# Rounding x one iteration later on VectorE, and subtracting two transposed h blocks on VectorE instead of TensorE

## The chip, the cores and the metric

The kernel runs on one core of a Trainium2 chip. The metric is the device time of one execution in microseconds, as the median of several runs. Engines are named as in the profile: PE is TensorE (PEld its weight loads), DVE is VectorE, ACT is ScalarE, POOL is GpSimd, SP is SyncE, which only starts transfers here.

## The reference

The input x has 32 x 512 tokens of 256 values. A linear recurrence layer comes first, then a feed-forward layer whose inputs and weights are rounded to an FP4 grid in blocks of 16; each is followed by a residual and a layer norm. Everything is float32.

```python
u = gelu(x @ W_u.T + b_u) * sigmoid(x @ W_g.T + b_g)
s_t = s_{t-1} @ A.T + (u @ Bm.T)_t ;  y_t = s_t @ Cm.T + D
x = layernorm(x + y)
def fp4_quant_dequant(x):            # per block of 16
    scale = max(max|x| / 6, 1e-12)
    return GRID[searchsorted(MID, |x / scale|)] * sign(x) * scale
gate = q(x) @ q(w_gate).T ; up = q(x) @ q(w_up).T      # 256 -> 704
h = silu(gate) * up
out = layernorm(x + q(h) @ q(w_down).T)                # 704 -> 256
```

## The kernel before

Three blocks follow each other: `scan_block` (projections, the recurrence in 16 pairs of steps, the rounding of the weights), a short `carry_block`, and `tile_block`, from about 490 us of the span to its end. The change is in `tile_block` alone. It works through 128 tiles of 128 tokens each. Every engine has its own instruction stream, written out by hand, with semaphores (`wait_ge`, `then_inc`) between them; the order of the code in `iteration` is the order on the engine. Nothing is scheduled by a tool.

An iteration of the pipeline works on several tiles at once. With `mid` as the tile n whose gate and up products are made, `new` is n+4 (the recurrence's output is added to x), `quant` n+3 (x is normed and its scale found), `rescaled` n+2 (rounded x gets its scale back), `nxt` n+1 (x is transposed), `prev` n-1 (h is scaled and rounded), `old` n-2 (h is transposed and multiplied by w_down), `late` n-3 (the residual is added), `done` n-4 (second norm, store). The loop body holds 8 iterations.

PE multiplies in fp32r, so each operand is split in a high part (`xT_hi`, `hT_hi`) and a low part (`xT_lo`, `hT_lo`, what the high part left out), and three products are summed. The low part of x is made by DVE: PSUM minus `xT_hi` (L1467). The low part of h is made by PE and ACT: PE adds minus one times `hT_hi` onto the transposed h in PSUM (L1320, a 256-column matmul for the last two of six blocks, in bank `HT_B`, then a 512-column one for the first four, in bank `HT_A`), and ACT copies the rest out (L1408, twice).

Rounding to the grid takes three steps: POOL scales x into `x_grid` (L1211), ACT takes the magnitude into PSUM, `x_mag` (L1433), and DVE adds and subtracts a rounding step (L135, by `round_up`, and L1517), which gives `x_q`. POOL then multiplies by the unit (L1193). For h, DVE scales (L1461, by `h_inv` from its reciprocal L1522), ACT takes the magnitude (L1399), DVE rounds (L135 and L150), and POOL multiplies by the unit (L1201 for the last 64 columns, L1205 for all). L135, L145 and L150 are lines of helpers, so x and h share them; the tile names tell which is meant.

The names of the profile are those of the buffers: `x_tok` also holds the small tiles (scales, sums, norm factors) and one of the two h buffers, `x_first` holds the other, and `h_q` also `h_mag`.

POOL's order in an iteration is: L1182 (D onto x, every second one), L1188 (the low part of a state group, in every fourth one, called closing here), L1193, L1201, L1205, L1211, and the norm factors of two layer norms in four small operations, L1222, L1223, L1226 (a power) and L1228. ACT starts every iteration with a wait for L1228 and then runs L1375 (`hT_hi`, last two blocks), L1383 (norm of x), L1389 (`xT_hi`), L1393 (`hT_hi`, first four), L1399, L1402, L1408, L1420 (silu), L1360 (squares), L1433.

Of the kernel before, what the change touches and what calls it, by code (L numbers as in the profile page):

```python
# [18 lines left out]
F32 = mybir.dt.float32  # L19
F32R = mybir.dt.float32r  # L20
ACT = mybir.ActivationFunctionType
ALU = mybir.AluOpType
# [913 lines left out]
def tile_block(nc, allocator, sem, bank, w_pair, r_even, ident, Dbc, A2_hi, A2_lo, CC_hi, CC_lo, x_tok,  # L936
               last_state, guT_hi, guT_lo, wdT_hi, wdT_lo, wd_tail, x_rows, out_rows):
    with ExitStack() as stack:
# [102 lines left out]
        hT_lo_ready = sem("hT_lo_ready")  # L1041
        minus_ready = sem("minus_ready")
# [192 lines left out]
        def _(pe):  # L1235
# [41 lines left out]
            def iteration(m, at):  # L1277
                new, nxt, mid, old = (Tile(m, at, n) for n in (AHEAD, 1, 0, -BEHIND))

                if old.live:  # L1280
                    pe.wait_ge(h_q_ready, old.n + 1)
                    pe.wait_ge(h_tail_ready, old.n + 1)

                    need(pe, hT_lo_ready, 2 * old.n)
                    turn(bank[:, HT_B, 0:P], h_q[:, 4 * P:5 * P], True, False)
                    t_ = turn(bank[:, HT_B, P:2 * P], h_q[:, 5 * P:6 * P], False, not nxt.live)
# [26 lines left out]
                if old.live:  # L1313
                    pe.wait_ge(hT_hi_ready, 2 * old.n + 2)
                    if nxt.live:

                        pe.wait_ge(xT_lo_ready, nxt.n + 1)
                    for b, chunks in ((HT_B, slice(4, KCH)), (HT_A, slice(0, 4))):
                        part = hT_hi[:, chunks, :].rearrange("p c t -> p (c t)")
                        pe.matmul(bank[:, b, 0:part.shape[1]], minus_ident[:, :], part, start=False, stop=True,  # L1320
                                  skip_group_check=True).then_inc(hT_rest, 1)
# [16 lines left out]
                if old.live:  # L1338
                    pe.wait_ge(hT_lo_ready, 2 * old.n + 2)
# [14 lines left out]
        def _(act):  # L1354
# [8 lines left out]
            def iteration(m, at):  # L1363
# [40 lines left out]
                if old.live:  # L1404
                    for n, (b, chunks) in enumerate(((HT_B, slice(4, KCH)), (HT_A, slice(0, 4)))):
                        act.wait_ge(hT_rest, 2 * old.n + n + 1)
                        part = hT_lo[:, chunks, :].rearrange("p c t -> p (c t)")
                        act.activation(part, bank[:, b, 0:part.shape[1]], ACT.Copy).then_inc(hT_lo_ready, 1)  # L1408
# [32 lines left out]
        def _(dve):  # L1441
# [6 lines left out]
            def iteration(m, at):  # L1448

                new, quant, nxt, mid, prev, late = (Tile(m, at, n) for n in (AHEAD, AHEAD - 1, 1, 0, -1, -JOIN))  # L1450
# [7 lines left out]
                if prev.live:  # L1458

                    dve.wait_ge(h_inv_ready, prev.n + 1)  # L1460
                    dve.scalar_tensor_tensor(blocks16(h_of(prev)), blocks16(h_of(prev)), BELOW_ONE, spread(h_inv, P, INNER),  # L1461
                                             ALU.mult, ALU.mult).then_inc(h_scaled, 1)
                if quant.live:
                    dve.wait_ge(x1_ready, quant.n + 1)
                if nxt.live:
                    dve.wait_ge(xT_hi_ready, nxt.n + 1)
                    dve.tensor_tensor(xT_lo[:, nxt.parity], bank[:, HT_B, XT_AT:512].rearrange("p (c t) -> p c t", t=P),  # L1467
                                      xT_hi[:, nxt.parity].bitcast(F32), ALU.subtract).then_inc(xT_lo_ready, 1)
                if quant.live:
# [39 lines left out]
                if quant.live:  # L1509
                    dve.wait_ge(x_mag_ready, quant.n + 1)  # L1510
                    round_up(dve, x_grid, x_mag, x_rounded)
# [3 lines left out]
                if quant.live:  # L1515
                    dve.wait_ge(x_rounded, quant.n + 1)
                    dve.scalar_tensor_tensor(x_q[:, quant.parity, :], x_mag, STEP_MIN, x_grid, ALU.max, ALU.subtract,  # L1517
                                             reverse1=True).then_inc(x_grid_ready, 1)
# [33 lines left out]
```

## Time and profile before

| | |
|---|---|
| Median of 3 runs | 1549.58 us (1548.13 to 1551.3) |
| The profiled execution | 1550.26 us, span 1548.4 us |
| Mean granted clock of TensorE | 0.991 |
| Busy, share of the span | PE 97%, PEld 85%, DVE 78%, ACT 60%, POOL 44% |
| First and last L1201 on POOL (128 of them) | 489.6 and 1534.9 us |

The span is what the rows cover, from the first to the last instruction; the device time lies 1.9 us above it. Busy time is the union of an engine's instructions, and pipelined matmuls overlap, so a PE that is busy for 97% can still have room. The shares mean over both stages; the change lies in the second.

### The profile page before, as it was taken

The numbers are of one execution on the slowest core, as the hardware profiler recorded it, in microseconds if no ns is written. First come the engines' busy times: TensorE is split into PE (matmuls) and PEld (weight loads), VectorE is DVE, ScalarE is ACT, GpSimd is POOL, SyncE is SP. The second block draws the span as 40 slices with busy tenths as digits, with TensorE's granted clock in tenths as the row PEclk, the third lists the DMA queues.
The fourth block names the chain that finished last, engine by engine and source line by source line (L and its number), as shares of the span: only waits on it lengthen the run. The fifth ranks groups of instructions, "written<-read, shape, count | busy, mean of one in ns | idle before, by whom it ended". The sixth has DMA issues, their size and how long they took to land.

```text
span 1548.4 us, 29450 instructions
## 1 busy us (share of the span) xinstructions
PE 1501.2 (97%) x8754; PEld 1317.9 (85%) x8754; DVE 1211.1 (78%) x2785; ACT 924.6 (60%) x2094; POOL 685.1 (44%) x1176
## 2 busy tenths in 40 slices
PE   6999999999978999999999999999999999999997
PEld 5788888888866988988989989989988988989886
DVE  3555666665436998999999999999999999999885
ACT  3333333343424776776776776676777777777765
POOL 1001010110005566566556556555665665665663
PEclk9999999999998999999999999999999999999999
DMA  4011111111000000000000000000000000000000
GB/s 148 28 41 41 41 41 41 43 38 55 14 24 1 21 22 28 26 22 27 24 24 24 24 24 24 24 27 21 24 27 20 24 27 22 22 27 24 25 25 25
DMA packets 48928, 46.69 MB, mean 30 GB/s; under 512 B 4336, under 2 KB 48624, under 8 KB 48880
## 3 DMA queue, kind: packets, MB, share of 16 engines
q1 hardware_dynamic: 48192, 45.96, 9.6%
q8 instruction: 25, 0.41, 0.1%
q10 hardware_dynamic: 688, 0.13, 0.1%
q14 instruction: 23, 0.19, 0.0%
HBM read 29.30 MB, written 16.78 MB: 30 GB/s over the span
## 4 chain that ended last, share of the span: by engine, by line
DVE 28%; POOL 16%; issue 14%; ACT 7%; PE 4%; POOLq 0%; DVEq 0%; ACTq 0%; DMA 0%
DVE h_q L150 6%; POOL h_q L1205 5%; POOL x_grid L1211 4%; DVE xT_lo L1467 3%; DVE x_tok L1470 2%; POOL h_q L1201 2%; POOL x_tok L1226 2%; DVE x_grid L135 2%; DVE x_tok L135 2%; ACT bank L1433 2%; DVE x_first L1461 2%; DVE x_tok L1522 2%; DVE x_tok L1474 2%; PE bank L1248 2%; ACT r_even L1383 2%
## 5 line engine op out<-in xcount | busy, mean ns | idle before, releaser
L1248 PE MATMUL bank<-guT_hi,xT_hi 128*128 128x512 f32 (+1 forms) x768 | 299.5, 390 | 0.0
L1248 PE MATMUL bank<-guT_hi,xT_lo 128*128 128x512 f32 (+1 forms) x768 | 287.8, 375 | 0.0
L1248 PE MATMUL bank<-guT_lo,xT_hi 128*128 128x512 f32 (+1 forms) x768 | 286.6, 373 | 0.0
L1201 POOL TENSOR_TENSOR h_q<-h_q,x_tok 128x64 f32<-128x64 f32 x128 | 37.6, 294 | 368.1 <-DVE h_q L150 368.1
L1344 PE MATMUL bank<-wdT_hi,hT_hi 128*128 128x256 f32 x640 | 180.9, 283 | 2.1 <-ACT hT_lo L1408 2.0
L1205 POOL TENSOR_TENSOR h_q<-h_q,x_tok 128x704 f32<-128x704 f32 x128 | 178.4, 1393 | 10.0
L1344 PE MATMUL bank<-wdT_hi,hT_lo 128*128 128x256 f32 x640 | 181.1, 283 | 0.0
L1344 PE MATMUL bank<-wdT_lo,hT_hi 128*128 128x256 f32 x640 | 180.9, 283 | 0.0
L305 POOL TENSOR_TENSOR r_even<-x_tok,Dbc 128x1024 f32 x14 | 33.8, 2413 | 324.5 <-PE bank L340 324.5
L1248 PEld LDWEIGHTS bank<-guT_lo,xT_hi 128*128 128x128 f32 x768 | 145.4, 189 | 21.7
L1248 PEld LDWEIGHTS bank<-guT_hi,xT_lo 128*128 128x128 f32 x768 | 144.5, 188 | 22.1
L494 ACT ACTIVATE u<-bank,bias_u 128x512 f32<-128x512 f32 x64 | 44.2, 690 | 199.2 <-PE bank L320 199.2
L1248 PEld LDWEIGHTS bank<-guT_hi,xT_hi 128*128 128x128 f32 x768 | 145.2, 189 | 18.2
L594 DVE SCALAR_TENSOR_TENSOR u<-gate,u 128x512 f32<-128x512 f32 x64 | 46.5, 727 | 140.3 <-ACT gate L498 140.3
L1360 ACT ACTIVATE squares<-r_even,x_tok 128x256 bf16 (+1 forms) x248 | 128.3, 517 | 31.6 <-DVE r_even L1494 16.7
L1240 PE MATMUL bank<-ident,h_q 128*128 128x128 f32 x768 | 126.8, 275 | 4.4 <-POOL h_q L1205 4.1
L1375 ACT ACTIVATE hT_hi<-bank 128x256 fp32r<-128x256 f32 x128 | 49.4, 386 | 135.0 <-POOL x_tok L1228 129.3
L1408 ACT ACTIVATE hT_lo<-bank 128x256 fp32r<-128x256 f32 (+1 forms) x256 | 111.7, 491 | 30.6 <-PE bank L1320 30.6
L1344 PEld LDWEIGHTS bank<-wdT_hi,hT_hi 128*128 128x128 f32 x640 | 121.7, 190 | 3.4 <-ACT hT_lo L1408 3.4
L1344 PEld LDWEIGHTS bank<-wdT_hi,hT_lo 128*128 128x128 f32 x640 | 122.3, 191 | 0.0
L1344 PEld LDWEIGHTS bank<-wdT_lo,hT_hi 128*128 128x128 f32 x640 | 121.9, 190 | 0.0
L1433 ACT ACTIVATE bank<-x_grid 128x256 f32<-128x256 f32 x128 | 49.6, 388 | 114.2 <-POOL x_grid L1211 114.1
(207 smaller groups left out, 4410.4 us busy)
## 6 DMA issues: line engine op xcount, KB each, us to landing
out_dram<-r_even SPq DMA_DIRECT2D x124, 128.0 KB, 1.7
x_tok<-in_L_attn_x_dram SPq DMA_DIRECT2D x30, 512.0 KB, 3.6
r_even<-in_L_attn_x_dram SPq DMA_DIRECT2D x60, 128.0 KB, 2.1
r_even<-in_L_attn_x_dram SPq DMA_DIRECT2D x2, 512.0 KB, 5.6
w_all<-in_L_ffn_w_down_dram SPq DMA_DIRECT2D x1, 704.0 KB, 7.7
w_all<-in_L_ffn_w_gate_dram SPq DMA_DIRECT2D x1, 640.0 KB, 5.5
w_all<-in_L_ffn_w_up_dram SPq DMA_DIRECT2D x1, 640.0 KB, 6.6
x_first<-in_L_attn_x_dram SPq DMA_DIRECT2D x4, 128.0 KB, 2.1
```

The source lines that it names most:

```text
L135: dve.scalar_tensor_tensor(grid, mag, STEP_MIN, grid, ALU.max, ALU.add).then_inc(ready, 1)
L150: dve.scalar_tensor_tensor(mag, mag, STEP_MIN, grid, ALU.max, ALU.subtract, reverse1=True).then_inc(ready, 1)
L1201: pool.tensor_tensor(blocks16(h_q[:, INNER:KCH * P]), blocks16(h_mag[:, INNER - KLAST:INNER]), spread(h_unit[:, prev.parity, (INNER - KLAS ...
L1205: pool.tensor_tensor(blocks16(h_mag), blocks16(h_mag), spread(h_unit[:, prev.parity, :], P, INNER), ALU.mult).then_inc(h_q_ready, 1)
L1211: pool.tensor_tensor(blocks16(x_grid), blocks16(row(quant)), spread(x_inv, P, DIM), ALU.mult).then_inc(x_scaled, 1)
L1240: return pe.matmul(out, block, ident[:, :], start=first, stop=last, is_transpose=True)
L1248: mm = pe.matmul(flat[:, a:b], x[:, kh, :], w[:, kh, a:b], start=i == 0, stop=i == len(todo) - 1)
L1344: pe.matmul(bank[:, FFN, 0:DIM], a[:, c, :], w[:, c, :], start=c == 0 and i == 0, stop=False)
L1360: act.activation(squares[:, :], x, ACT.Square, bias=sums[:, now, which:which + 1], scale=-float(DIM), accum_out=var[:, now, which:which + ...
L1375: act.activation(hT_hi[:, 4:KCH, :], bank[:, HT_B, 0:2 * P].rearrange("p (c t) -> p c t", t=P), ACT.Copy).then_inc(hT_hi_ready, 1)
L1408: act.activation(part, bank[:, b, 0:part.shape[1]], ACT.Copy).then_inc(hT_lo_ready, 1)
L1433: act.activation(x_mag, x_grid, ACT.Abs, scale=ROUND).then_inc(x_mag_ready, 1)
```

## The change

DVE's rounding of x (`round_up`, L135, and the subtraction L1517) is taken from the iteration in which x is scaled and put into the next one, behind the scaling of h (L1461) and ahead of the low part of x (L1467). It works on the same tile as before, which is now `rescaled` and no longer `quant`. The low part of the last two blocks of h is no longer made by PE and ACT: PE's 256-column matmul and ACT's 256-wide copy go, and DVE makes one subtraction out of PSUM behind L1467. A new semaphore, `hT_tail_lo_ready`, tells PE of it; `hT_lo_ready` and `hT_rest` now count once per tile.

```diff
@@ PE
-                    need(pe, hT_lo_ready, 2 * old.n)
+                    need(pe, hT_lo_ready, old.n)
+                    need(pe, hT_tail_lo_ready, old.n)
...
                     pe.wait_ge(hT_hi_ready, 2 * old.n + 2)
-                    if nxt.live:
-
-                        pe.wait_ge(xT_lo_ready, nxt.n + 1)
-                    for b, chunks in ((HT_B, slice(4, KCH)), (HT_A, slice(0, 4))):
-                        part = hT_hi[:, chunks, :].rearrange("p c t -> p (c t)")
-                        pe.matmul(bank[:, b, 0:part.shape[1]], minus_ident[:, :], part, start=False, stop=True,
-                                  skip_group_check=True).then_inc(hT_rest, 1)
+                    part = hT_hi[:, 0:4, :].rearrange("p c t -> p (c t)")
+                    pe.matmul(bank[:, HT_A, :], minus_ident[:, :], part, start=False, stop=True,
+                              skip_group_check=True).then_inc(hT_rest, 1)
...
-                    pe.wait_ge(hT_lo_ready, 2 * old.n + 2)
+                    pe.wait_ge(hT_lo_ready, old.n + 1)
+                    pe.wait_ge(hT_tail_lo_ready, old.n + 1)
@@ ACT
-                    for n, (b, chunks) in enumerate(((HT_B, slice(4, KCH)), (HT_A, slice(0, 4)))):
-                        act.wait_ge(hT_rest, 2 * old.n + n + 1)
-                        part = hT_lo[:, chunks, :].rearrange("p c t -> p (c t)")
-                        act.activation(part, bank[:, b, 0:part.shape[1]], ACT.Copy).then_inc(hT_lo_ready, 1)
+                    act.wait_ge(hT_rest, old.n + 1)
+                    part = hT_lo[:, 0:4, :].rearrange("p c t -> p (c t)")
+                    act.activation(part, bank[:, HT_A, :], ACT.Copy).then_inc(hT_lo_ready, 1)
@@ DVE, behind the scaling of h
+                if rescaled.live:
+                    dve.wait_ge(x_mag_ready, rescaled.n + 1)
+                    round_up(dve, x_grid, x_mag, x_rounded)
+                    dve.wait_ge(x_rounded, rescaled.n + 1)
+                    dve.scalar_tensor_tensor(x_q[:, rescaled.parity, :], x_mag, STEP_MIN, x_grid, ALU.max,
+                                             ALU.subtract, reverse1=True).then_inc(x_grid_ready, 1)
@@ DVE, behind the low part of x
+                if old.live:
+                    dve.wait_ge(hT_hi_ready, 2 * old.n + 1)
+                    dve.tensor_tensor(hT_lo[:, 4:KCH, :], bank[:, HT_B, 0:2 * P].rearrange("p (c t) -> p c t", t=P),
+                                      hT_hi[:, 4:KCH, :].bitcast(F32), ALU.subtract).then_inc(hT_tail_lo_ready, 1)
@@ DVE, behind the block maxima of h
-                if quant.live:
-                    dve.wait_ge(x_mag_ready, quant.n + 1)
-                    round_up(dve, x_grid, x_mag, x_rounded)
                 if mid.live:
                     dve.wait_ge(h_amax_ready, mid.n + 1)
                     unit(dve, h_unit[:, mid.parity, :], h_amax, h_scales)
-                if quant.live:
-                    dve.wait_ge(x_rounded, quant.n + 1)
-                    dve.scalar_tensor_tensor(x_q[:, quant.parity, :], x_mag, STEP_MIN, x_grid, ALU.max, ALU.subtract,
-                                             reverse1=True).then_inc(x_grid_ready, 1)
```

On DVE, in the loop body, from the block maxima of h to the block maxima of x, this stands before (line numbers of the kernel before; the semaphores waited for in brackets):

```order
L1507 TENSOR_REDUCE x_tok<-x_tok 128x44 [waits h_ready]
L135 SCALAR_TENSOR_TENSOR x_grid<-bank,x_grid 128x256 [waits x_mag_ready]
L145 TENSOR_SCALAR x_tok<-x_tok 128x44 [waits h_amax_ready]
L1517 SCALAR_TENSOR_TENSOR x_q<-bank,x_grid 128x256 [waits x_rounded]
L1522 RECIPROCAL x_tok<-x_tok 128x44 [waits h_scales]
L1455 ISA [waits ffn_ready]
L1455 SCALAR_TENSOR_TENSOR r_even,x_tok<-bank,r_even 128x256
L1461 SCALAR_TENSOR_TENSOR x_tok<-x_tok 128x704 [waits h_inv_ready]
L1464 REGISTER_ALU
L1467 TENSOR_TENSOR xT_lo<-bank,xT_hi 128x256 [waits xT_hi_ready,x1_ready]
L1470 TENSOR_REDUCE x_tok<-r_even 128x16
```

And this of the changed kernel, at the same place, where L1507 is now line 1516, L1522 line 1524, L1455 line 1454, L1461 line 1460, L1517 line 1466, L1467 line 1472 and L1470 line 1479:

```order
L1516 TENSOR_REDUCE x_tok<-x_tok 128x44 [waits h_ready]
L145 TENSOR_SCALAR x_tok<-x_tok 128x44 [waits h_amax_ready]
L1524 RECIPROCAL x_tok<-x_tok 128x44 [waits h_scales]
L1454 ISA [waits ffn_ready]
L1454 SCALAR_TENSOR_TENSOR r_even,x_tok<-bank,r_even 128x256
L1460 SCALAR_TENSOR_TENSOR x_tok<-x_tok 128x704 [waits h_inv_ready]
L135 SCALAR_TENSOR_TENSOR x_grid<-bank,x_grid 128x256 [waits x_mag_ready]
L1466 SCALAR_TENSOR_TENSOR x_q<-bank,x_grid 128x256 [waits x_rounded]
L1469 REGISTER_ALU
L1472 TENSOR_TENSOR xT_lo<-bank,xT_hi 128x256 [waits xT_hi_ready,x1_ready]
L1475 ISA
L1476 TENSOR_TENSOR hT_lo<-bank,hT_hi 128x256 [waits hT_hi_ready]
```

The two roundings of x moved from ahead of the reciprocal to behind the scaling of h, and the subtraction of line 1476 is new.

On PE, around the negative identity in an iteration with an output of the recurrence, this stands before:

```order
L1248 MATMUL bank<-guT_hi,xT_lo 128x512
L1320 MATMUL bank<-hT_hi,minus_ident 128x256 [waits xT_lo_ready,hT_hi_ready]
L1320 MATMUL bank<-hT_hi,minus_ident 128x512
L1266 MATMUL bank<-CC_hi,S_hi 128x512 [waits r1_ready,s_new_lo]
```

In the changed kernel the negative identity is one instruction with one wait:

```order
L1318 MATMUL bank<-hT_hi,minus_ident 128x512 [waits hT_hi_ready]
```

The 256-column matmul and the wait for `xT_lo` are gone; what stands ahead and behind is as before. POOL's instructions and their order are the same in both kernels.

## Rows read from the trace of the kernel before

**Rows 1.** The chain that ended last, 1000 to 1020 us, shares by line.
```profile
by line: issue 28.2%; DVE h_q L150 12.4%; POOL h_q L1205 8.1%; POOL x_grid L1211 6.3%; DVE xT_lo L1467 6.2%; DVE x_tok L1470 5.1%; POOL h_q L1201 4.5%; DVE x_grid L135 4.2%; DVE x_tok L1522 4.2%; ACT bank L1433 4.0%; DVE x_first L1461 3.2%;
```

**Rows 2.** Table of waits, 700 to 1400 us: total us, times, longest us.
```profile
POOL h_q L1201 <- DVE h_q L150: 244.4, 85, 3.7
...
DVE x_grid L135 <- ACT bank L1433: 31.3, 70, 0.6
...
PEld bank L1320 <- ACT hT_hi L1393: 17.9, 42, 0.7
```

**Rows 3.** Timeline of POOL, one ordinary iteration: start us, duration us, instruction.
```profile
1002.88 0.30 POOL L1201 TENSOR_TENSOR h_q<-h_q,x_tok 128x64 f32<-128x64 f32 x1 [3.59 <-DVE h_q L150]
...
1004.60 0.62 POOL L1211 TENSOR_TENSOR x_grid<-r_even,x_tok 128x256 f32<-128x256 f32 x1
...
1005.60 0.70 POOL L1226 TENSOR_TENSOR x_tok<-x_tok 128x2 f32<-128x2 f32 x1
1006.38 0.20 POOL L1228 TENSOR_TENSOR x_tok<-x_tok 128x4 f32<-128x4 f32 x1
...
1010.86 0.29 POOL L1201 TENSOR_TENSOR h_q<-h_q,x_tok 128x64 f32<-128x64 f32 x1 [2.31 <-DVE h_q L150]
```

**Rows 4.** Timeline of ACT, the same iteration.
```profile
1006.61 0.38 ACT L1375 ACTIVATE hT_hi<-bank 128x256 fp32r<-128x256 f32 x1 [0.91 <-POOL x_tok L1228]
...
1007.38 0.37 ACT L1389 ACTIVATE xT_hi<-bank 128x256 fp32r<-128x256 f32 x1
...
1008.13 0.80 ACT L1399 ACTIVATE h_q<-x_tok 128x704 f32<-128x704 f32 x1
```

**Rows 5.** Timeline of DVE, the same iteration.
```profile
1004.31 0.89 DVE L1507 TENSOR_REDUCE x_tok<-x_tok 128x44 f32<-128x704 f32 x1
...
1006.08 0.18 DVE L145 TENSOR_SCALAR x_tok<-x_tok 128x44 f32<-128x44 f32 x1
...
1007.16 0.91 DVE L1461 SCALAR_TENSOR_TENSOR x_tok<-x_tok 128x704 f32<-128x704 f32 x1
1008.00 0.41 DVE L1467 TENSOR_TENSOR xT_lo<-bank,xT_hi 128x256 fp32r<-128x256 f32 x1
1008.33 0.40 DVE L1470 TENSOR_REDUCE x_tok<-r_even 128x16 f32 x1
...
1008.85 0.17 DVE L145 TENSOR_SCALAR x_tok<-x_tok 128x16 f32<-128x16 f32 x1
1008.96 0.89 DVE L135 SCALAR_TENSOR_TENSOR x_tok<-h_q,x_tok 128x704 f32<-128x704 f32 x1
...
1009.93 0.85 DVE L150 SCALAR_TENSOR_TENSOR h_q<-h_q,x_tok 128x704 f32<-128x704 f32 x1
```

**Rows 6.** Timeline of PE around L1320.
```profile
1001.25 0.28 PE L1257 MATMUL bank<-S_hi,A_lo 128*128 128x256 f32 x1
1001.37 0.52 PE L1320 MATMUL bank<-hT_hi,minus_ident 128*128 128x256 f32 x2
1001.72 0.34 PE L1248 MATMUL bank<-guT_hi,xT_hi 128*128 128x384 f32 x1
```

**Rows 7.** Timeline of the drain, the last iterations, DVE and POOL.
```profile
1514.01 0.89 DVE L1507 TENSOR_REDUCE x_tok<-x_tok 128x44 f32<-128x704 f32 x1
...
1515.78 0.89 DVE L1461 SCALAR_TENSOR_TENSOR x_tok<-x_tok 128x704 f32<-128x704 f32 x1
1515.88 0.84 POOL L1228 TENSOR_TENSOR x_tok<-x_tok 128x2 f32<-128x2 f32 x1
```

**Rows 8.** Timeline of a closing iteration, POOL and DVE.
```profile
1018.85 0.29 POOL L1201 TENSOR_TENSOR h_q<-h_q,x_tok 128x64 f32<-128x64 f32 x1 [3.60 <-DVE h_q L150]
...
1025.13 0.62 POOL L1193 TENSOR_TENSOR x_q<-x_q,x_tok 128x256 f32<-128x256 f32 x1
1025.14 0.65 DVE L1474 TENSOR_SCALAR x_tok<-x_tok 128x16 f32<-128x16 f32 x1
...
1027.66 0.29 POOL L1201 TENSOR_TENSOR h_q<-h_q,x_tok 128x64 f32<-128x64 f32 x1 [1.91 <-DVE h_q L150]
```

More of the change, by code:

```diff
@@ L1041, in tile_block @@
         hT_lo_ready = sem("hT_lo_ready")
+        hT_tail_lo_ready = sem("hT_tail_lo_ready")
         minus_ready = sem("minus_ready")
@@ L1448, in iteration @@
             def iteration(m, at):
-                new, quant, nxt, mid, prev, late = (Tile(m, at, n) for n in (AHEAD, AHEAD - 1, 1, 0, -1, -JOIN))
+                new, quant, rescaled, nxt, mid, prev, old, late = (Tile(m, at, n) for n in (
+                    AHEAD, AHEAD - 1, AHEAD - 2, 1, 0, -1, -BEHIND, -JOIN))
                 now = mid.parity
```

## Prediction

> **What bounds the kernel now.** TensorE is busy for 97% of the span, so the first suspicion is that PE sets the pace. The chain of waits is the view to read against that. In 20 us of the steady stage it consists of DVE, POOL and ACT lines and waiting gaps, and PE is not among its lines [rows 1]. The table of waits agrees: over 700 us (85 iterations of about 8.24 us) PE waits 17.9 us for ACT at L1320, 0.21 us an iteration, so PE is nearly full but has a little room; POOL waits for DVE's L150 in every single iteration [rows 2].
>
> The timeline of one ordinary iteration then shows a closed ring. POOL starts L1201 at 1002.88, goes on through L1205, L1211 and the four small norm operations with nothing to wait for from another engine, and ends L1228 at 1006.58 [rows 3]. ACT, which stands in its queue at L1375 behind the wait for the norm, starts 0.03 us later, ends L1389 at 1007.75 and L1399 at 1008.93 [rows 4]. DVE's L135 on h starts 0.03 us after that, L150 at 1009.93 [rows 5], and 0.93 us later POOL starts L1201 again: 7.98 us around [rows 3]. DVE's own side of this ring is only just in time: L1467 starts at 1008.00, and its small L145 at 1008.85 lets L135 start at 1008.93 at the earliest, when it starts at 1008.96 [rows 5]. So two paths of the same ring, one through ACT L1399 and one through L1467, end within 0.03 us of each other. An iteration that closes a state group is longer, 8.81 us from L1201 to L1201, and there DVE's L1474 takes 0.65 us and ends together with POOL's L1193, where the same small kind of operation otherwise takes 0.17 [rows 5, 8].
>
> The ring runs through no PE instruction. Whatever makes it longer lengthens the stage, and taking work from PE does not shorten it.
>
> **The change, part by part.**
>
> PE loses one 256-column matmul per tile. A 256-column one holds PE for 0.12 us from start to start, and the pair at L1320 for 0.35 [rows 6], so 0.12 us x 128 = 15 us of PE time, plus its weight load, and the wait for xT_lo. PE is not on the ring, so I book 0; it would be worth 15 us if PE set the pace. ACT loses the 256-wide half of L1408, which stands behind L1399 and ahead of nothing on the ring: 0. POOL's order of instructions does not change. L1193 now waits for the x rounding of its own iteration, which by the sum below ends near 1007.8; L1193 would then run to about 1008.5, and POOL idles until 1010.86 anyway: 0.
>
> DVE gains one 256-wide subtraction behind L1467. It has the shape of L1467, which holds DVE 0.33 us from its start to that of L1470 [rows 5]. This lies on the second path of the ring. The x rounding (L135 on x, L1517) leaves its place between L1507 and L1461, where DVE waited 31.3 us in the 85 iterations for ACT [rows 2], and comes behind L1461. So that wait goes, and L1461 moves ahead by more than a microsecond. This looks like the gain of the change. The question is what L1461 meets at its new place.
>
> Where L1461 goes is shown in the drain, where no x is left to round: from the end of L1507 (1514.90) to the start of L1461 (1515.78) it is 0.88 us [rows 7]. In the steady iteration L1507 ends at 1005.20 [rows 5], so L1461 would start at 1006.08 and not at 1007.16. But POOL's L1228 starts only at 1006.38 [rows 3]. L1461 reads h and h_inv, both in SBUF. In the drain L1228 starts 0.10 us behind L1461, takes 0.84 us and ends at 1516.72, 0.05 us after L1461 [rows 7], where it takes 0.20 in the steady stage [rows 3]: the small POOL operation is held until the long DVE one is through. With L1461 at 1006.08 to 1006.97, L1228 then ends at 1007.02 and not at 1006.58: 0.44 us later, on the ring.
>
> That is for iterations with a state step (L1499 on DVE). Without it DVE could be about 0.33 us earlier, but then L145 meets POOL's L1211, which runs to 1005.22 [rows 3]; as L1474 waits for L1193 [rows 8], L145 would wait for L1211, and L1461 starts at about the same time. If L145 does not wait there, L1228 is late by 0.11 in these.
>
> The Trainium skill ("SBUF — State Buffer", section "Who interferes with whom") says that a VectorE instruction with two SBUF inputs and a GpSimd instruction that reads SBUF exclude each other, the later one blocking until the first is finished. The trace agrees for L1228 [rows 7]. By the letter L1226, which starts before L1461, would also hold L1461; that is a rival below.
>
> What is late next: ACT's L1375, L1383 and L1389 shift by 0.44, so L1389 ends at 1008.19. L1467 starts 0.03 later, 1008.22, the new subtraction at 1008.55, L1470 at 1008.88 instead of 1008.33. From there to L1201 nothing changes: plus 0.55 us. By then DVE has long done the x rounding: L1461 holds DVE 0.84 us (1007.16 to 1008.00), L135 on x about 0.47 (an estimate: the 0.41 of the equally wide L1467 and some hundredths for the wait of L1517 on its result), L1517 0.33; that is 1007.72 [rows 5]. So 0.44 of the 0.55 is the hold, and 0.11 the new subtraction less what DVE had in hand (L1467 could have started at 1007.78).
>
> In the closing iterations the same 0.44 and 0.33 come, but L1474 then starts about when L1193 has ended, so its 0.48 us of waiting is used up first: plus 0.2 to 0.3, I take 0.2.
>
> **Sum.** Of 128 tiles about 124 iterations have both h and x work, 31 of them closing. 93 x 0.55 + 31 x 0.2 = 57 us; for the chance that iterations without a state step lose less I take 55. The drain gains some tenths (one matmul and one ACT half less on a serial end), left out. On the profiled execution's 1550.3 us this gives 1605, and on the median of the runs, 0.7 us lower, still about 1605.
>
> **Rivals.** A: PE sets the pace after all and the freed 0.12 us come through in every iteration: 1550 - 15 = 1535. For it speaks the 97%; against it, that the ring's 7.98 us contain no PE and that PE itself waits at L1320. It decides only if the ring after the change stays under the 8.1 us an iteration that PE then needs (8.24 less 0.12): so neither the hold nor the longer DVE side may cost anything.
>
> B: L1228 slips through without being held, because its reads are only a few elements. Then only the 0.11 us remain: 93 x 0.11 = 10 us, 1560. Against it stands the drain, where the same instruction is held.
>
> C: DVE comes later than worked out (L1504 waits for PE, as it does in some iterations), so that L1228 is first. If L1461 starts at 1006.40, L1467 starts 1.65 us later, at 1008.05, the subtraction at 1008.38 and L1470 at 1008.71, plus 0.38: 93 x 0.38 = 35, 1585. So the escape from the hold costs nearly as much as the hold.
>
> D: the exclusion works the other way as well, and L1461 waits until L1226 ends at 1006.30. It would end at 1007.19 and L1228 at 1007.24: 0.66 late, 0.77 an ordinary iteration and 0.42 a closing one, 72 + 13 = 85 us, 1635. Against it: L145, a small DVE operation of the kind that L1193 held up, ran its normal 0.18 us inside L1226 [rows 3, 5, 8].
>
> **How the numbers follow.** My forecast (1590 to 1620) 0.60, D 0.12, C 0.10, B 0.10, A 0.06, and 0.02 that gains and losses cancel. 1605 is the value of the forecast. The range, 1565 to 1635, takes in C and about two thirds of D and leaves out A, B and the upper part of D. A measurement of this kernel can tell about 0.2% (3 us) from no change. A alone is faster: 0.06; within 0.2%: 0.03; slower: 0.91.
>
> **What would show it.** Right: L1228's mean well above 0.2 us, ending just behind the L1461 of the changed kernel (its line 1460); POOL's interval from L1201 to L1201 near 8.5 us in ordinary iterations; PE idle at its L1240 for POOL's h_q or at L1320 for hT_hi; no DVE wait left for x_mag. Wrong: L1228 stays at 0.2 us with L1461 running beside it (B), L1226 or L1461 longer than 0.9 (D), or an interval of 7.98 and a chain that goes through PE (A).

## The result, and the profile after

| | before | after |
|---|---|---|
| Median | 1549.22 us (1547.95 to 1551.3, 6 runs) | 1601.3 us (1599.36 to 1603.56, 6 runs) |
| Ratio after/before, 95% interval | | 1.0334 [1.0321, 1.0347] |
| Profiled execution, span | 1550.26 us, 1548.4 us | 1601.82 us, 1600.0 us |
| First to last multiply of the last 64 columns of h on POOL (L1201, after: L1202) | 489.6 to 1534.9 us | 491.6 to 1587.0 us |
| PE busy between 600 and 1400 us | 796.63 us | 759.65 us |

The change costs 52 us. The tile stage, measured from the first to the last of the 128 multiplies on POOL, grew from 1045.3 to 1095.4 us, which is 50.1. The start of that stage moves by some us between executions (487.1 to 494.1 us in the kernels below), so stages are compared from here on, beside the medians.

The line of busy times, on the page of the changed kernel:

```profile
PE 1503.8 (94%) x8626; PEld 1303.6 (81%) x8626; DVE 1252.1 (78%) x2913; ACT 886.1 (55%) x1966; POOL 703.1 (44%) x1176
```

PE has lost its 128 matmuls, and the kernel is slower all the same. The chain that ended last, from 1000 to 1020 us (against [rows 1]):

```profile
by line: issue 22.8%; DVE h_q L150 8.3%; POOL x_tok L1227 7.0%; DVE hT_lo L1476 6.2%; POOL x_grid L1212 6.2%; POOL x_tok L1229 5.9%; ACT r_even L1382 5.4%; DVE x_tok L1479 5.1%; DVE x_tok L1460 4.0%; DVE x_tok L135 4.0%; DVE x_first L135 4.
```

Four lines are new in the part shown: the norm's power operation L1227 (L1226 before) at 7.0%, the subtraction L1476 at 6.2%, the norm's small last operation L1229 (L1228 before) at 5.9%, and ACT's norm of x L1382 (L1383 before) at 5.4%. The table of waits, 700 to 1400 us (line waiting, line waited for: total us, times, longest), which now holds 81 iterations and not 85:

```profile
POOL h_q L1202 <- DVE h_q L150: 218.9, 81, 3.1
ACT bank L1431 <- POOL x_grid L1212: 113.5, 81, 1.4
ACT hT_hi L1374 <- POOL x_tok L1229: 105.1, 81, 1.4
DVE xT_lo L1472 <- ACT xT_hi L1388: 51.0, 71, 1.1
POOL x_q L1194 <- DVE x_q L1466: 35.2, 50, 0.8
PEld bank L1318 <- ACT hT_hi L1392: 31.3, 37, 1.2
```

DVE's wait of 31.3 us for `x_mag` [rows 2] is gone. In its place DVE waits 51.0 us for `xT_hi`, and POOL 35.2 us for the x rounding that used to be ready. PE waits longer than before at the negative identity. Here is the place where the time goes: POOL's small operation over the stretch 700 to 1400 us (durations in ns: shortest/median/longest), then POOL's timeline over one iteration without a state step and one, a closing one, with it:

```profile
L1229 POOL TENSOR_TENSOR x_tok<-x_tok x81: 201/501/666, 705.6 to 1396.8; 128x4 f32<-128x4 f32 x81
```

```profile
1004.56 0.29 POOL L1202 TENSOR_TENSOR h_q<-h_q,x_tok 128x64 f32<-128x64 f32 x1 [2.37 <-DVE h_q L150]
...
1006.28 0.62 POOL L1212 TENSOR_TENSOR x_grid<-r_even,x_tok 128x256 f32<-128x256 f32 x1
...
1007.28 0.70 POOL L1227 TENSOR_TENSOR x_tok<-x_tok 128x2 f32<-128x2 f32 x1
1008.06 0.51 POOL L1229 TENSOR_TENSOR x_tok<-x_tok 128x4 f32<-128x4 f32 x1
1009.38 0.62 POOL L1194 TENSOR_TENSOR x_q<-x_q,x_tok 128x256 f32<-128x256 f32 x1 [0.81 <-DVE x_q L1466]
1013.15 0.29 POOL L1202 TENSOR_TENSOR h_q<-h_q,x_tok 128x64 f32<-128x64 f32 x1 [3.15 <-DVE h_q L150]
...
1016.64 0.66 POOL L1229 TENSOR_TENSOR x_tok<-x_tok 128x4 f32<-128x4 f32 x1
...
1019.65 0.62 POOL L1194 TENSOR_TENSOR x_q<-x_q,x_tok 128x256 f32<-128x256 f32 x1
1022.27 0.29 POOL L1202 TENSOR_TENSOR h_q<-h_q,x_tok 128x64 f32<-128x64 f32 x1 [2.00 <-DVE h_q L150]
```

The same 128x4 operation took 0.20 us before [rows 3]. DVE's timeline of these iterations says why:

```profile
1006.77 0.19 DVE L145 TENSOR_SCALAR x_tok<-x_tok 128x44 f32<-128x44 f32 x1
...
1007.62 0.89 DVE L1460 SCALAR_TENSOR_TENSOR x_first<-x_first,x_tok 128x704 f32<-128x704 f32 x1
1008.42 0.42 DVE L135 SCALAR_TENSOR_TENSOR x_grid<-bank,x_grid 128x256 f32<-128x256 f32 x1
1008.88 0.42 DVE L1466 SCALAR_TENSOR_TENSOR x_q<-bank,x_grid 128x256 f32<-128x256 f32 x1
1009.98 0.42 DVE L1472 TENSOR_TENSOR xT_lo<-bank,xT_hi 128x256 fp32r<-128x256 f32 x1 [0.68 <-ACT xT_hi L1388]
1010.32 0.41 DVE L1476 TENSOR_TENSOR hT_lo<-bank,hT_hi 128x256 fp32r<-128x256 f32 x1
...
1016.35 0.89 DVE L1460 SCALAR_TENSOR_TENSOR x_tok<-x_tok 128x704 f32<-128x704 f32 x1
```

L1460, the scaling of h, runs from 1007.62 to 1008.51, and L1229 ends at 1008.57. In the next iteration L1460 ends at 1017.24 and L1229 at 1017.30. Both times POOL's four-element operation is let go 0.06 us behind the end of the long DVE one. And ACT, whose copies of PSUM stand in its queue behind the wait for the norm, follows:

```profile
1008.73 0.39 ACT L1374 ACTIVATE hT_hi<-bank 128x256 fp32r<-128x256 f32 x1 [1.41 <-POOL x_tok L1229]
...
1009.50 0.37 ACT L1388 ACTIVATE xT_hi<-bank 128x256 fp32r<-128x256 f32 x1
```

L1388 ends at 1009.87, DVE starts L1472 0.11 us later, and the new L1476 stands behind it.

Counted from one L1202 to the next, the 8 iterations of the loop body now take 9.12, 8.45, 8.34, 8.58, 9.12, 8.45, 8.60 and 8.45 us, 69.1 together, where before they took 8.81, 7.99, 8.31, 8.13, 8.81, 7.99, 7.98 and 7.99, 66.0 together. The difference of 3.1 us times 16 rounds is the 50 us.

### The profile page after: what moved, and what is told of

It reads as the page before. It is cut to its first block, busy times and chain, and to the rows that moved or that the text cites. A ratio compares the mean times of both kernels' runs of the same rounds, so it can differ in the third digit from the quotient of the medians.

```text
span 1600.0 us, 29017 instructions
## 1 busy us (share of the span) xinstructions
PE 1503.8 (94%) x8626; PEld 1303.6 (81%) x8626; DVE 1252.1 (78%) x2913; ACT 886.1 (55%) x1966; POOL 703.1 (44%) x1176
## 4 chain that ended last, share of the span: by engine, by line
DVE 22%; POOL 20%; issue 12%; ACT 8%; PE 8%; POOLq 0%; DVEq 0%; ACTq 0%; DMA 0%
DVE h_q L150 6%; POOL x_tok L1227 5%; POOL x_tok L1229 4%; POOL x_grid L1212 4%; ACT r_even L1382 3%; PE bank L1249 3%; POOL h_q L1206 3%; DVE x_tok L135 3%; DVE hT_lo L1476 3%; DVE x_first L135 2%; DVE x_tok L1479 2%; POOL h_q L1202 2%; ACT xT_hi L1388 2%; PE bank L1343 1%; ACT S_hi L1379 1%
## 5 line engine op out<-in xcount | busy, mean ns | idle before, releaser
L1202 POOL TENSOR_TENSOR h_q<-h_q,x_tok 128x64 f32<-128x64 f32 x128 | 37.5, 293 | 348.8 <-DVE h_q L150 348.8
L1241 PEld LDWEIGHTS bank<-ident,h_q 128*128 128x128 f32 x768 | 88.6, 141 | 43.7 <-POOL h_q L1206 35.0
```

The costliest lines, as they stand in the source:

```text
L1202: pool.tensor_tensor(blocks16(h_q[:, INNER:KCH * P]), blocks16(h_mag[:, INNER - KLAST:INNER]), spread(h_unit[:, prev.parity, (INNER - KLAS ...
L1241: return pe.matmul(out, block, ident[:, :], start=first, stop=last, is_transpose=True)
```

## The experiments

| kernel | median us | ratio to before, 95% | stage us |
|---|---|---|---|
| change as given | 1601.3 | 1.0334 [1.0321, 1.0347] | 1095.4 |
| x rounding moved, alone | 1599.13 | 1.0323 [1.0305, 1.0340] | 1092.5 |
| subtraction on DVE, alone | 1570.4 | 1.0138 [1.0121, 1.0155] | 1065.6 |
| both, x rounding ahead of the scaling of h | 1567.83 | 1.0115 [1.0093, 1.0137] | 1061.3 |
| x rounding moved, but ahead of the scaling of h, alone | 1548.94 | 0.9997 [0.9986, 1.0008] | 1043.0 |
| before, low part of two h blocks left out | 1548.43 | 0.9993 [0.9982, 1.0004] | 1043.4 |
| magnitude of h and D reordered, with x moved ahead | 1581.31 | 1.0199 [1.0182, 1.0216] | 1076.8 |
| the same, with both parts | 1590.56 | 1.0269 [1.0252, 1.0286] | 1083.8 |
| before, ACT's copies ahead of its wait for the norm | 1536.11 | 0.9906 [0.9885, 0.9927] | 1030.5 |
| the same, x moved ahead | 1537.21 | 0.9902 [0.9883, 0.9921] | 1031.5 |
| the same, both parts, x split around the scaling of h | 1553.19 | 1.0014 [1.0002, 1.0026] | 1049.0 |
| the same, x split, without the subtraction | 1537.92 | 0.9910 [0.9890, 0.9930] | 1032.0 |

The first group takes the change apart. Theory: the hold of L1228 by L1461 and, smaller, the subtraction on DVE's side of the ring. Rivals: DVE's mere load, and PE's pace.

**The x rounding alone.** The kernel before, with the two roundings of x one iteration later behind the scaling of h, and the low part of h left with PE and ACT.

```diff
@@ DVE, behind the scaling of h
+                if rescaled.live:
+                    dve.wait_ge(x_mag_ready, rescaled.n + 1)
+                    round_up(dve, x_grid, x_mag, x_rounded)
...
@@ DVE, behind the block maxima of h
-                if quant.live:
-                    dve.wait_ge(x_mag_ready, quant.n + 1)
-                    round_up(dve, x_grid, x_mag, x_rounded)
...
```

> Only the rounding of x is moved, behind the scaling of h; the low part of h stays with PE and ACT as before. Theory H (the moved scaling of h holds POOL's last norm operation, and the added subtraction lengthens DVE's side of the ring): the hold stays, 0.30 us where there is no state step and 0.45 where there is one, and goes through ACT's path to L135; the 0.17 us of the subtraction are gone. That is 0.25 to 0.30 us an iteration on the mean: 1580 us, 1570 to 1590. Rival DVE-load (the loss is the added work on DVE, 128 x 0.33 us = 42 us): no added work, so 1549. Rival PE-pace: 1549 too, since PE does what it did.

It took 1599.13 us, nearly the whole loss of the change by itself, and 19 us more than expected. The hold is there, and longer than in the changed kernel. POOL's operation over 700 to 1400 us, POOL and DVE in an iteration without a state step, and a row of the table of waits:

```profile
L1228 POOL TENSOR_TENSOR x_tok<-x_tok x81: 201/661/874, 701.9 to 1393.9; 128x4 f32<-128x4 f32 x81
```

```profile
1018.77 0.29 POOL L1201 TENSOR_TENSOR h_q<-h_q,x_tok 128x64 f32<-128x64 f32 x1 [1.91 <-DVE h_q L150]
...
1022.27 0.80 POOL L1228 TENSOR_TENSOR x_tok<-x_tok 128x4 f32<-128x4 f32 x1
```

```profile
1019.42 0.89 DVE L1511 TENSOR_TENSOR x_first<-bank,x_first 128x704 f32<-128x704 f32 x1 [0.38 <-PE bank L1248]
...
1022.13 0.89 DVE L1462 SCALAR_TENSOR_TENSOR x_first<-x_first,x_tok 128x704 f32<-128x704 f32 x1
```

```profile
DVE x_first L1511 <- PE bank L1248: 16.4, 40, 0.5
```

DVE waits 0.38 us here for PE's product (L1511 is L1513 of the changed kernel), so the scaling of h starts 3.36 us behind L1201 and not 3.06 as in the changed kernel. It still comes ahead of L1228 (3.50), and the later it comes in ahead, the longer it holds it: 0.80 us instead of 0.51. The expectation had taken the place of the scaling as given and only the subtraction's term away. So relief of PE and ACT, which the second part of the change brings, does count while the hold is there: it brings the scaling of h forward. Apart, the two parts cost 47.2 and 20.3 us of the stage; together 50.1.

**The subtraction alone.** The changed kernel with the x rounding put back in its old place.

```diff
@@ DVE, behind the scaling of h
-                if rescaled.live:
-                    dve.wait_ge(x_mag_ready, rescaled.n + 1)
-                    round_up(dve, x_grid, x_mag, x_rounded)
...
@@ DVE, behind the block maxima of h
+                if quant.live:
+                    dve.wait_ge(x_mag_ready, quant.n + 1)
+                    round_up(dve, x_grid, x_mag, x_rounded)
...
```

> Only the low part of the last two h blocks is moved from PE and ACT to DVE; x is rounded where it was. Theory H: no hold, L1228 at 0.2 us, but the 0.33 us of the subtraction stand on DVE's side of the ring, which had 0.03 us to spare: plus 0.3 us in ordinary iterations, about 0 in closing ones, 1577 us (1567 to 1585). Rival DVE-load: 42 us, 1591. Rival PE-pace: 15 us less, 1534.

1570.4 us. L1229 is back at 0.20 us in all its 83 executions in 700 to 1400 us (201 to 205 ns). The subtraction holds DVE 0.33 us, from its own start to that of the next row:

```profile
940.03 0.41 DVE L1470 TENSOR_TENSOR hT_lo<-bank,hT_hi 128x256 fp32r<-128x256 f32 x1
940.36 0.40 DVE L1473 TENSOR_REDUCE x_tok<-r_even 128x16 f32 x1
```

Ordinary iterations take 8.21 to 8.28 us, and 8.63 in the one of 8 at the loop's edge, 0.15 to 0.32 more than before; closing ones take 8.80, as before: there the wait for POOL's multiply of x swallows the 0.33. PE has its 15 us less to do and returns nothing.

**Both parts, x rounding ahead of the scaling of h.** The same instructions as in the changed kernel; only two blocks on DVE change places.

```diff
+                if rescaled.live:
+                    dve.wait_ge(x_mag_ready, rescaled.n + 1)
+                    round_up(dve, x_grid, x_mag, x_rounded)
...
                 if prev.live:

                     dve.wait_ge(h_inv_ready, prev.n + 1)
...
-                if rescaled.live:
-                    dve.wait_ge(x_mag_ready, rescaled.n + 1)
-                    round_up(dve, x_grid, x_mag, x_rounded)
...
```

> The changed kernel with the two x roundings ahead of the scaling of h and no longer behind it; the same instructions on every engine. Theory H: the scaling of h starts 0.8 us later, after POOL's last norm operation, which is 0.2 us again; what is left is the subtraction, 0.1 to 0.15 us an ordinary iteration: 1560 us, 1553 to 1570. Rival DVE-load: as the changed kernel, 1601. Rival PE-pace: 1535.

1567.83 us: two thirds of the loss are gone with no instruction less on any engine. That refutes DVE's load as the cause, and shows the hold as a matter of place. L1229 takes 0.20 us in all 83 executions (201 to 203 ns). What is left of the loss is the subtraction, and a meeting that every iteration with a state step now has: the scaling of h starts inside POOL's addition of D. In the kernel before only the iteration at the loop's edge has it (L1461 takes 1.16 to 1.18 us in 11 of 85). POOL, then DVE:

```profile
951.70 0.20 POOL L1229 TENSOR_TENSOR x_tok<-x_tok 128x4 f32<-128x4 f32 x1
951.91 0.73 POOL L1183 TENSOR_TENSOR r_even<-r_even,Dbc 128x256 f32 x1
952.61 1.27 POOL L1194 TENSOR_TENSOR x_q<-x_q,x_tok 128x256 f32<-128x256 f32 x1
```

```profile
952.21 1.18 DVE L1466 SCALAR_TENSOR_TENSOR x_tok<-x_tok 128x704 f32<-128x704 f32 x1
953.32 0.41 DVE L1472 TENSOR_TENSOR xT_lo<-bank,xT_hi 128x256 fp32r<-128x256 f32 x1
```

The scaling of h takes 1.18 us and POOL's L1194 1.27, where alone they take 0.89 and 0.62. The long multiply is not new: the kernel before has it in 21 of 85 iterations. What the meeting costs was not separated; ordinary iterations with a step take 8.27 us, as they do with the subtraction alone.

**The x rounding ahead of the scaling of h, alone.** The kernel before with the block of the first experiment one place earlier, ahead of L1461.

> Only the rounding of x is moved, into the next iteration but ahead of the scaling of h; the low part of h as before. Theory H: no hold and no subtraction; DVE's side of the ring gets about 0.2 us of room, ACT's side through the magnitude of h stays at 7.98 us: no gain, 1549 us (1545 to 1552). A theory by which DVE's wait for x_mag (0.37 us an iteration) was a cost in itself expects 1549 less 45, or down to PE's own pace, about 1537.

1548.94 us, and ordinary iterations of 7.98 us as before. The wait of 31.3 us on DVE [rows 2] is gone, and nothing came of it: that path ends at ACT's L1399, which waits for the norm's copies ahead of it and not for DVE. So the move is worth nothing where it does no harm.

**Less work for PE.** The kernel before, without the low part of the last two h blocks: one matmul of the negative identity, two of its products with w_down and the ACT copy are left out of the computation.

```diff
@@ PE
-                    for b, chunks in ((HT_B, slice(4, KCH)), (HT_A, slice(0, 4))):
...
+                    part = hT_hi[:, 0:4, :].rearrange("p c t -> p (c t)")
+                    pe.matmul(bank[:, HT_A, :], minus_ident[:, :], part, start=False, stop=True,
+                              skip_group_check=True).then_inc(hT_rest, 1)
...
+                        for i, (a, w) in enumerate(terms[:3 if c < 4 else 2]):
```

> The kernel before without the low part of the last two h blocks: PE's 256-column matmul at L1320, ACT's 256-wide copy and the two products that use it are left out, and DVE gets nothing for it. This leaves out part of the computation. It is the saving of the change without its price, and more: three 256-column matmuls, 0.36 us of PE and 0.38 us of ACT an iteration. Theory H (the ring POOL, ACT, DVE sets the pace, PE is off it): 1549 us, 1544 to 1551. Rival PE-pace: 128 x 0.36 = 46 us less, 1503; with PE's waits kept still below 1520.

Three 256-column matmuls an iteration, 0.36 us, are gone, and the time stays at 1548.43 us, [0.9982, 1.0004] of before. PE's line on its page:

```profile
PE 1471.7 (95%) x8370; PEld 1271.3 (82%) x8370; DVE 1206.8 (78%) x2785; ACT 888.9 (57%) x1966; POOL 683.6 (44%) x1176
```

So a PE that is busy for 97% of the span was not the bound of the kernel before, as its absence from the chain [rows 1] said; rival A falls with this. The chain alone would be weak evidence: on the page of the run before this one, which takes the same time, PE has 37% of the chain, where on the page of the kernel before it has 4%. The ring and PE are that close to each other.

**A shorter ring, first try.** If POOL's norm, ACT and DVE make the ring, it can be shortened on ACT: the magnitude of h (L1399) goes ahead of the copy of the first four h blocks (L1393), and POOL adds D behind the multiply of x. Tried with the x rounding moved ahead alone, and with both parts.

```diff
@@ ACT, behind the copy of xT_hi
-                if old.live:
-                    act.wait_ge(turned_a, old.n + 1)
-                    act.activation(hT_hi[:, 0:4, :], bank[:, HT_A, :].rearrange("p (c t) -> p c t", t=P),
-                                   ACT.Copy).then_inc(hT_hi_ready, 1)
                 if prev.live:
                     act.wait_ge(h_scaled, prev.n + 1)

                     need(act, turned_a, prev.n)
                     act.activation(h_mag, h_of(prev), ACT.Abs, scale=ROUND).then_inc(h_mag_ready, 1)
+                if old.live:
+                    act.wait_ge(turned_a, old.n + 1)
+                    act.activation(hT_hi[:, 0:4, :], bank[:, HT_A, :].rearrange("p (c t) -> p c t", t=P),
+                                   ACT.Copy).then_inc(hT_hi_ready, 1)
```

> The rounding of x one iteration later and ahead of the scaling of h, as in the run that moved only that, and two orders changed to shorten the ring: ACT takes the magnitude of h ahead of the first four blocks of hT_hi, not behind them, and POOL adds D to x behind the unit of x, not ahead of it, so that the scaling of h doesn't meet it. Theory H: the magnitude of h comes 0.3 to 0.48 us earlier, DVE's side then ends at about 7.75 us instead of 7.98; PE (8.1 us of work) becomes the bound: 1549 less 8 to 16, 1537, unless the later hT_hi holds PE at its negative identity, which would give that back: 1530 to 1555. If the ring weren't the bound: 1549 or more.

> The same two orders on the kernel with both parts of the change and the rounding of x ahead of the scaling of h: PE without the 256-column matmul, DVE with the subtraction. Theory H: DVE's side of the ring is what binds, through the subtraction, 8.1 to 8.15 us in every iteration without a group's end: the order on ACT gains nothing, the one on POOL takes 0.13 us off the iterations with a state step: 1568 less 5 to 8, 1561 (1555 to 1567). If ACT's side had bound it: 1545.

1581.31 and 1590.56 us; both expectations failed, by 44 and 30 us. The hold is not back: POOL's last norm operation takes 0.20 us in all 82 and 81 executions in 700 to 1400 us. PE's waits for the copy that was put last, in the first and in the second kernel, 700 to 1400 us:

```profile
PEld bank L1320 <- ACT hT_hi L1398: 38.6, 41, 1.3
```

```profile
PEld bank L1318 <- ACT hT_hi L1397: 49.7, 41, 1.3
```

It was 17.9 us before [rows 2]. In the first of the two, iterations of 7.83 us alternate with others of 8.20 to 8.67: the ring became shorter in some, and in others DVE waits for PE, which is late by its wait at L1320 (for L1248 16.6 us, where before it was 10.5, and 13.0 for L1266, which before had no row among the waits). PE has some 0.2 us an iteration in hand, so putting off a copy that it waits for is the likely cause there. It is not the only one. In the closing iterations of the first kernel POOL's addition of D, at its new place, meets DVE's L150 (shortest/median/longest in ns; the median of the kernel before is 844):

```profile
L150 DVE SCALAR_TENSOR_TENSOR h_q<-h_q,x_tok x41: 837/1259/1266, 704.0 to 1384.3; 128x704 f32<-128x704 f32 x41
```

Those iterations take 9.20 us where they took 8.81, which is over a third of what a round of 8 lost. The two orders were not run apart.

**A shorter ring, second try.** The copies of PSUM don't need the norm; they only stand behind ACT's wait for it. In the kernel before, ACT's first two copies go ahead of the wait, the third carries it, and the norm of x follows.

```diff
-                if quant.live or done.live:
-                    act.wait_ge(norm_ready, norms)
                 if old.live:
                     act.wait_ge(turned_b, turns)
...
                 if nxt.live:
                     act.wait_ge(turned_b, turns)
...
+                if quant.live or done.live:
+                    act.wait_ge(norm_ready, norms)
                 if old.live:
                     act.wait_ge(turned_a, old.n + 1)
                     act.activation(hT_hi[:, 0:4, :], bank[:, HT_A, :].rearrange("p (c t) -> p c t", t=P),
                                    ACT.Copy).then_inc(hT_hi_ready, 1)
+                if new.live and new.closes is not None:
...
+                if quant.live:
+
+                    act.activation(row(quant), row(quant), ACT.Identity,
+                                   bias=norm[:, before, 0, 1:2], scale=norm[:, before, 0, 0:1]).then_inc(x1_ready, 1)
```

> The kernel before with ACT's copies out of PSUM (hT_hi of the last two blocks, xT_hi) moved ahead of its wait for the norm, where ACT idles about 0.9 us an iteration; the first four blocks of hT_hi carry that wait, then the norm of x. So 0.9 us are taken off ACT's part of the ring, and PE's wait at the negative identity goes. Theory H: the ring has a second path, POOL's scaling of x, ACT's magnitude of x, DVE's rounding of x and scaling of h, which stays at about 7.95 us: no gain, 1547 us (1542 to 1551). Rival PE-pace: PE's 0.21 us of waiting an iteration come back, 1549 less 26, 1523.

1536.11 us, 0.9906 [0.9885, 0.9927] of before. The expectation of no gain failed: it put the second path at 7.95 us, and most ordinary iterations now take 7.89. ACT's timeline of an ordinary iteration:

```profile
1006.04 0.38 ACT L1373 ACTIVATE hT_hi<-bank 128x256 fp32r<-128x256 f32 x1 [0.51 <-PE bank L1240]
1006.32 0.38 ACT L1379 ACTIVATE xT_hi<-bank 128x256 fp32r<-128x256 f32 x1
1006.58 0.61 ACT L1385 ACTIVATE hT_hi<-bank 128x512 fp32r<-128x512 f32 x1
```

The copies wait for PE's transposes (L1240) and no longer for POOL. Closing iterations take 8.67 us. The chain that ended last between 1000 and 1010 us is now PE's alone:

```profile
by line: PE bank L1248 47.2%; PE bank L1344 17.9%; PE bank L1266 13.7%; PE bank L1240 8.7%; PE bank L1257 7.1%; PE bank L1320 4.7%; PE bank L1347 2.4%
```

PE is busy for 799.37 of the 800 us from 600 to 1400. This version beats both kernels.

**The change on top of it.** With ACT's copies early, the x rounding ahead of the scaling of h; both parts, with the scaling of h between the two roundings of x in iterations that have a step; and this split without the subtraction. `x_up` and `x_back` are the two roundings of x.

```diff
+                between = not new.even
+                x_up()
+                if not between:
+                    x_back()
                 if prev.live:

                     dve.wait_ge(h_inv_ready, prev.n + 1)
...
+                if between:
+                    x_back()
```

> The same on ACT, and the rounding of x one iteration later, ahead of the scaling of h; no subtraction on DVE. Theory H: now both paths of the ring are shorter, to about 7.7 us in iterations without a state step, 7.95 in those with one; closing iterations stay near 8.8 us; PE's 8.1 us become the bound: 1549 less 8 to 16, 1537 (1530 to 1545). If ACT's path had not been a bound: 1549.

> The same on ACT, both parts of the change, and in iterations of tiles to which POOL adds D (those with a state step) the scaling of h stands between the two roundings of x, in the others behind both, so that it meets neither POOL's last norm operation nor its addition of D for long. Theory H: the subtraction lies on DVE's side, 8.0 us in all ordinary iterations, PE needs 8.0: 1547 us (1540 to 1556).

> As the run before without the subtraction on DVE (PE and ACT make the low part as before). Theory H: the ring is about 7.7 us in all ordinary iterations, so PE's 8.1 us bind: 1536 us (1530 to 1544); against the kernel with the x roundings together the gain is at most 2 us, since PE binds there too.

1537.21, 1553.19 and 1537.92 us. The first and the third came as expected, the second 6 us above its 1547 and inside its range; with PE as the bound the place of the x rounding is worth nothing. With the subtraction, ordinary iterations take 8.02 to 8.04 us (8.20 at the loop's edge) and not 7.89, and the relief of PE doesn't come through: the chain is back on DVE and POOL, and the subtraction is the 15 us between the second and the third of these kernels.

## Why the prediction came out as it did

**The bound** was read rightly: the ring through POOL, ACT and DVE, with PE off it. Leaving out 0.36 us an iteration of PE's work changed nothing, and putting ACT's copies ahead of the wait for the norm, which are on the ring, took 0.9% off. The second run alone would not tell ring from PE, since PE's wait for `hT_hi` at L1320 goes with it; the first one does.

**The hold** was there as predicted, and large. In iterations with a state step the scaling of h starts 3.20 us behind L1202, as worked out, and L1229 ends 4.15 us behind it and not the 3.70 that it has unheld: 0.45 later, where 0.44 was predicted. Without a state step one step of the working failed. L145 does wait for POOL's L1212, as the prediction expected, but the wait sets the end of L145, and not its start. In the changed kernel, an iteration without a state step:

```profile
1023.99 0.62 POOL L1212 TENSOR_TENSOR x_grid<-r_even,x_tok 128x256 f32<-128x256 f32 x1
```

```profile
1024.42 0.24 DVE L145 TENSOR_SCALAR x_tok<-x_tok 128x44 f32<-128x44 f32 x1
```

In 38 of the 40 such iterations between 700 and 1400 us L145 starts 0.16 to 0.21 us ahead of the end of L1212, takes 0.20 to 0.26 us and not its 0.19, and ends 0.04 us behind L1212, as L1474 ended 0.04 us behind L1193 in [rows 8]. (The L145 at 1006.77, shown further up, is one of the other two and keeps its 0.19.) The prediction let it run its whole length behind L1211 and so had L1460 start at about the same 3.20 us. It starts at 3.05, and the hold is 0.30, neither the 0.44 nor the 0.11 that the prediction gave for the two cases.

The Trainium skill ("SBUF — State Buffer", section "Who interferes with whom") says that the shared pair of ports is an exclusive lock, and that a VectorE instruction with two SBUF inputs contends with a GpSimd instruction that reads SBUF. L1229 agrees, let go 0.06 us behind L1460. L1227 does not: in the iteration shown it runs from 1007.28 to 1007.98, L1460 starts inside it at 1007.62, and neither becomes longer (0.70 and 0.89 us). The measurement decides; rival D, which rested on this, is refuted.

**The subtraction** was mis-sized: 0.17 us net in the place of 0.11. The prediction let DVE's L1467 follow ACT's L1389 by 0.03 us, the distance read between ACT's L1399 and DVE's L135. Behind `xT_hi` it is 0.10 to 0.11. The row stood in the closing iteration of the kernel before, where L1467 is bound by that copy:

```profile
1023.88 0.37 ACT L1389 ACTIVATE xT_hi<-bank 128x256 fp32r<-128x256 f32 x1
...
1024.35 0.42 DVE L1467 TENSOR_TENSOR xT_lo<-bank,xT_hi 128x256 fp32r<-128x256 f32 x1 [0.33 <-ACT xT_hi L1389]
```

So an ordinary iteration lost 0.62 us with a step and 0.46 without, where 0.55 stood for both.

**Closing iterations** lost 0.31, and 0.2 was taken out of "0.2 to 0.3". In the changed kernel:

```profile
1018.63 0.37 ACT L1388 ACTIVATE xT_hi<-bank 128x256 fp32r<-128x256 f32 x1
```

```profile
1019.10 0.42 DVE L1472 TENSOR_TENSOR xT_lo<-bank,xT_hi 128x256 fp32r<-128x256 f32 x1 [1.06 <-ACT xT_hi L1388]
1019.44 0.41 DVE L1476 TENSOR_TENSOR hT_lo<-bank,hT_hi 128x256 fp32r<-128x256 f32 x1
...
1020.22 0.17 DVE L1483 TENSOR_SCALAR x_tok<-x_tok 128x16 f32<-128x16 f32 x1
```

L1483, 0.65 us long before [rows 8] (there L1474), is at its 0.17, so the 0.48 us in hand were used up. 0.45 for the hold and 0.33 for the subtraction, less 0.48, is 0.30. The working was right and its result was rounded the wrong way.

**Rival C** happens, in one iteration of 8, at the loop's edge: the scaling of h starts 3.58 us behind L1202, L1229 (at 3.50) is first and takes its 0.20, and this iteration takes 8.34 us. C's 0.38 on top of 7.98 is 8.36, so its price fits; but this iteration took 8.31 before, so it lost 0.03. The sum had no such term. In a round of 8 the terms are 2 x 0.31, 4 x 0.46, 0.62 and 0.03: 3.1 us, against 6 x 0.55 + 2 x 0.2 = 3.7 of the forecast's terms. The stage lost 50.1 us where the terms gave 57 and 55 was taken; the rest of the measured 52 lies outside the stage, whose start is 2.0 us later in this execution. So the forecast came close with terms whose errors have both signs: closing iterations and those with a step lost more, those without a step and the one at the loop's edge less. That they nearly cancel is luck; the mechanism is not.

**Nothing for PE and ACT** was right for the ring and wrong as a general statement: the x rounding alone, without that relief, makes L1228 last 0.66 us in the median instead of 0.50, because DVE then waits for PE ahead of the scaling of h. Rival B is refuted by the 0.50, rival A by the kernel with less work for PE.

## What to carry to other kernels

An instruction that a removed wait lets start earlier should be laid against what the other engines do at its new place: here a gain of a microsecond on DVE put a long two-input operation just ahead of a four-element one on POOL that ACT waits for, and two blocks exchanged on DVE took two thirds of the loss back. Price each distance between two engines by a row of the same pair of instructions, in an iteration where that wait is the last one, and price each kind of iteration on its own. Price a short held operation by the end of the one that holds it: here those of about 0.2 us ended 0.04 to 0.06 us behind it. Where work that does not need a result stands in an in-order queue behind the wait for that result, moving it ahead can shorten the ring; putting off a copy that the fullest engine waits for can make that engine late.

## What was not expected of the hardware

POOL's power operation L1227, 0.70 us long, runs beside the scaling of h on DVE and neither is held, while the 128x4 multiply L1229 behind it is held by the same instruction until 0.06 us after its end. In the kernel before, L1226 likewise let DVE's L145 run its 0.18 us inside it in all 85 iterations from 700 to 1400 us, while POOL's multiply L1212 holds L145 in the changed kernel. Nothing run here says which property of these operations makes the difference. Where the scaling of h starts inside POOL's 0.73 us addition of D (L1183), with the multiply of x behind it, DVE's 0.89 us become 1.18 and the multiply's 0.62 become 1.27, so that here both sides lose. The rows fit two holds, one behind the other: L1466 by L1183, as its 0.89 us counted back from its end (953.39) start 0.14 us ahead of the end of L1183 (952.64), and then L1194 by L1466, ending 0.49 us behind it.
